# Loads of a two-layer graph kernel shared by SyncE's and ScalarE's queues

## The chip, the cores and the metric

One Trainium2 chip, one core of it. The metric is the device time of one execution in microseconds (us), lower is better. The kernel before takes 555.7 us, the median of three runs (555.45 to 555.91).

## What is computed

`adj` is a 4096 x 4096 matrix in fp32 (sparse in content, stored dense), `x` has 4096 rows of 128 features. Two layers follow one another:

```python
# layer 0, spectral: adj stands for the eigenvectors
coefs = exp(-evals * clip(t[0], 1e-8))[:, None]
x1 = layernorm(x + adj @ (coefs * (adj.T @ x)))
# layer 1, graph convolution with symmetric normalisation
d = adj.sum(axis=1) ** -0.5          # 0 where infinite
h = (d[:, None] * adj * d[None, :]) @ x1
out = layernorm(x1 + h @ W.T + b)
```

`adj` is thus needed three times: once transposed against x, twice as it is. It has 64 MB, more than the on-chip memory holds, so it is read from HBM three times, some 201 MB.

## The kernel before, in words

**Tiles and passes.** The three products are three passes over `adj`. A *unit* is a 128 x 2048 block of it in fp32, 1 MB; a pass has 64 units, so the kernel has 192, numbered u = 0 to 191. Pass 0 (u < 64) computes adj.T @ x, pass 1 (64 to 127) the second product of layer 0, pass 2 the product of layer 1. Node rows go in groups of four tiles of 128; pass 0 spends eight units on each group.

**The work on one unit.** To multiply fp32 precisely, every operand is split in a high part (fp32r) and the rest, the low part. A unit goes through four stations:

1. SyncE issues its load into one of ten buffers `raw` (lines 183 to 194). Before it loads unit u it waits until the low part of unit u - 10 is made, since that was the last reader of the buffer.
2. ScalarE makes `high` from `raw` (`split_high`, lines 239 to 252), six buffers; in pass 0 the same instruction sums rows, and a short second one reads the sum. It waits for the load, and for TensorE to be done with unit u - 6.
3. VectorE makes `low` from `raw` and `high` (`split_low`, line 566), five buffers; it waits for TensorE to be done with unit u - 5.
4. TensorE does 12 matmuls of 128 x 512 per unit (lines 388 to 403 in pass 0, 430 to 444 later): four of the high part with x's high part, four of the high part with x's low part, and four of the low part (line 402 in pass 0), which are the only ones that wait for VectorE.

**Pieces.** So that the start is quick, unit 0 comes in four pieces and units 1 to 7 in two halves (a, b in this text: 3a is the first half of unit 3); each piece has a transfer and a split of its own. All other units come as one transfer of 128 rows of 8 KB.

**Queues.** There are two DMA queues in use, of SyncE (q1) and of ScalarE (q10). ScalarE's is used only at the very start: a tile of x (line 233) and every second piece of units 0, 1 and 2 (lines 234 to 237). All else is on SyncE's, in one list by hand (lines 202 to 215): the units in order; before each unit with u % 8 = 4 in pass 0 the 256 KB of x for the next group of tiles (line 181); before unit 40 the small inputs; before units 120 and 130 two 1 MB reloads of x (line 199); and at the end the stores. Each engine works its list in order, so an instruction that waits holds up all behind it.

**Beside the units** ScalarE splits x for each group, evacuates the eight PSUM banks after every pass (`evacuate`), scales and normalises rows; VectorE does the matching low parts, residuals and statistics; GpSimd a few powers. All this is fixed in place by hand between the units, in lists that name after which unit each step comes (lines 308 to 374 for ScalarE).

Of the kernel before, what the change touches and what calls it, by code (L numbers as in the profile page):

```python
# [5 lines left out]
def spectral_gcn_kernel(  # L6
# [4 lines left out]
    small: bass.AP,  # L11
    out: bass.AP,
):

# [17 lines left out]
    P = nc.NUM_PARTITIONS  # L34
# [3 lines left out]
    BANKS = 8  # L38
# [3 lines left out]
    UNIT = GROUP * BANK  # L42
    HALVES = N // UNIT
    HALF_BANKS = BANKS // HALVES
    PASS = TILES * HALVES
    UNITS = 3 * PASS
    LAST = PASS - BANKS
    RAWS = 10
# [6 lines left out]
    SMALL = 5 * BANKS  # L55
    HALVED = BANKS - 1
    SHARED = 3
    PAIRED = 4
    HALF = GROUP // 2
    HALF_BANK = BANK // 2  # L60
# [3 lines left out]
    order = [(g, k) for g in range(GROUPS - 2) for k in range(BANKS)]  # L64
    order += [(g, k) for g in (GROUPS - 2, GROUPS - 1) for k in range(BANKS - PAIRED)]
    order += [(g, k) for k in range(BANKS - PAIRED, BANKS) for g in (GROUPS - 2, GROUPS - 1)]
    ends = [2 * PASS + order.index((GROUPS - 1, k)) for k in range(BANKS)]
    ended_by = {u: k for k, u in enumerate(ends)}

    def pieces(u):  # L70
        return HALF_BANKS if u == 0 else 2 if u <= HALVED else 1

    def piece_cols(u, p):
        width = UNIT // pieces(u)
        return slice(p * width, (p + 1) * width)

    def through(u, p=None):

        return sum(pieces(v) for v in range(u)) + (pieces(u) if p is None else p + 1)

    ctx = ExitStack()
    with ctx:
        def sb(name, shape, dt=fp32):
            return ctx.enter_context(nc.sbuf_tensor(name, shape, dt))

        def sem(name):
            return ctx.enter_context(nc.semaphore(name))

        raw = [sb(f"raw{s}", [P, UNIT]) for s in range(RAWS)]
# [38 lines left out]
        raw_loaded = [[sem(f"raw_loaded{s}_{p}") for p in range(pieces(s))] for s in range(RAWS)]  # L128
        high_ready = sem("high_ready")
        low_ready = sem("low_ready")  # L130
# [38 lines left out]
        def tiles_of(g):  # L169
            return slice(g * GROUP, (g + 1) * GROUP)  # L170
# [4 lines left out]
        def group_tiles(ap):  # L175
            return ap.rearrange("p (m c) -> p m c", m=GROUP)

        @block.sync
        def _(sp):
            def load_x(g):  # L180
                sp.dma_start(nodes[:, tiles_of(g), :], group_tiles(x[g * P:(g + 1) * P, :])).then_inc(x_loaded[g], 16)

            def load(u):
                if u >= RAWS:
                    sp.wait_ge(low_ready, through(u - RAWS))
                pas, s = divmod(u, PASS)
                if pas == 0:
                    source = adj[s * P:(s + 1) * P, 0:UNIT]
                else:
                    row = s if pas == 1 else order[s][0] * BANKS + order[s][1]  # L190
                    source = adj_t[row * P:(row + 1) * P, :]
                for p in range(0, pieces(u), 2 if u < SHARED else 1):
                    cols = piece_cols(u, p)
                    sp.dma_start(raw[u % RAWS][:, cols], source[:, cols]).then_inc(raw_loaded[u % RAWS][p], 16)  # L194

            def reload_x(h):
                sp.wait_ge(stat_ready, GROUPS + (h + 1) * GROUPS // HALVES)
                groups = slice(h * GROUPS // HALVES, (h + 1) * GROUPS // HALVES)
                sp.dma_start(nodes.rearrange("p (g m) c -> p g (m c)", g=GROUPS)[:, groups, :],
                             x.rearrange("(g p) n -> p g n", p=P)[:, groups, :]).then_inc(x_back[h], 16)  # L200

            load(0)
            load(1)
            sp.dma_start(nodes[:, 1:GROUP, :], x[0:P, C:GROUP * C].rearrange("p (m c) -> p m c", m=GROUP - 1))\
                .then_inc(x_loaded[0], 16)
            for u in range(2, UNITS):
                if u < PASS and u % BANKS == 4 and u // BANKS + 1 < GROUPS:
                    load_x(u // BANKS + 1)
                if u == SMALL:
                    sp.dma_start(small_sb[:, :], small).then_inc(small_loaded, 16)  # L210
                if u == PASS + LAST:
                    reload_x(0)
                if u == PASS + LAST + RAWS:
                    reload_x(1)
                load(u)
            for k in range(BANKS - 1):
                sp.wait_ge(result_ready, k + 1)
                cols = slice(k * GROUP * C, (k + 1) * GROUP * C)
                sp.dma_start(group_tiles(out[:, cols]), nodes[:, tiles_of(k), :]).then_inc(stored, 16)
            for h in range(2):  # L220
                if h == 0:
                    sp.wait_ge(result_ready, BANKS)
                else:
                    sp.wait_ge(result_ready, BANKS + 1)
                    sp.wait_ge(last_normed, 1)
                first = LAST_TILE + h * HALF
                sp.dma_start(out[:, first * C:(first + HALF) * C].rearrange("p (m c) -> p m c", m=HALF),
                             nodes[:, first:first + HALF, :]).then_inc(stored, 16)
            sp.wait_ge(stored, 16 * (BANKS + 1))

        @block.scalar
        def _(act):
            act.dma_start(nodes[:, 0, :], x[0:P, 0:C]).then_inc(first_x_loaded, 16)
            for u in range(SHARED):
                for p in range(1, pieces(u), 2):
                    cols = piece_cols(u, p)
                    act.dma_start(raw[u][:, cols], adj[u * P:(u + 1) * P, cols]).then_inc(raw_loaded[u][p], 16)

            def split_high(u):
                for p in range(pieces(u)):  # L240
                    cols = piece_cols(u, p)
                    act.wait_ge(raw_loaded[u % RAWS][p], 16 * (u // RAWS + 1))
                    if u >= HIGHS and p == 0:
                        act.wait_ge(products_done, u - HIGHS + 1)
                    if u < PASS:
                        tile, h = divmod(u, HALVES)
                        act.activation(high[u % HIGHS][:, cols], raw[u % RAWS][:, cols], ACT.Copy,  # L247
                                       accum_out=row_parts[:, tile:tile + 1, h * HALF_BANKS + p])\
                            .then_inc(high_ready, 1)
                    else:  # L250
                        act.activation(high[u % HIGHS][:, cols], raw[u % RAWS][:, cols], ACT.Copy)\  # L251
                            .then_inc(high_ready, 1)

            def stat_high_part(G):
                pas, g = divmod(G, GROUPS)
                if pas == 0:
                    act.wait_ge(x_loaded[g], 16)
                elif pas == 1:
                    act.wait_ge(bank_read, g + 1)
                if G >= STATS:  # L260
                    act.wait_ge(products_done, (G - STATS + 1) * BANKS)
                source = scaled[:, :, :] if pas == 2 else nodes[:, tiles_of(g), :]
                act.activation(stat_high[G % STATS][:, :, :], source, ACT.Copy).then_inc(stat_high_ready, 1)
# [45 lines left out]
            act.activation(stat_high[0][:, 0, :], nodes[:, 0, :], ACT.Copy).then_inc(first_stat_high, 1)  # L309
            act.wait_ge(constants_ready, 1)  # L310
            split_high(0)
            split_high(1)
            act.wait_ge(x_loaded[0], 16)
            act.activation(stat_high[0][:, 1:GROUP, :], nodes[:, 1:GROUP, :], ACT.Copy).then_inc(stat_high_ready, 1)
            for u in range(2, PASS):
                split_high(u)
                if u == SMALL + 5:
                    act.wait_ge(decay_step, 2)
                    act.activation(coefs[:, :], decay[:, :], ACT.Exp).then_inc(coefs_ready, 1)
                if u % BANKS == 5 and u // BANKS + 1 < GROUPS:  # L320
                    stat_high_part(u // BANKS + 1)
# [485 lines left out]
```

## Time and profile before

| | before |
|---|---|
| median of three runs | 555.7 us |
| the profiled execution | 556.27 us, of it span 554.4 us |
| TensorE matmul busy | 541.7 us (98%) |
| VectorE busy | 498.8 us (90%) |
| ScalarE busy | 436.2 us (79%) |
| loads issued by SyncE in passes 1 and 2 | 128, 10.0 us to landing (median) |
| loads of whole units issued by SyncE in pass 0 | 56, 21.6 us to landing (median) |
| read from HBM | 205.67 MB |

The span is what the profile covers, the few tenths to two us around it belong to the start and end of the execution. Engines in the rows: PE is TensorE's matmul, PEld its weight load, DVE VectorE, ACT ScalarE, POOL GpSimd, SPq and ACTq the DMA issues of SyncE and ScalarE. "raw", "high", "low" are the buffers named above. An idle time in brackets is that of the engine just before the instruction, and behind the arrow stands what ended it. A matmul's busy time is modelled from its pipeline, so a busy TensorE may still lose some hundredths.

### The profile page before, as it was taken

How to read it: one execution, taken by the hardware profiler on the slowest of the kernel's cores; microseconds unless marked ns; L12 is line 12 of the kernel's file. 1: busy time of each engine (PE TensorE's matmuls, PEld its weight loads, DVE VectorE, ACT ScalarE, POOL GpSimd, SP SyncE). 2: the span in 40 equal slices, each digit the busy share in tenths (PEclk: the TensorE clock that was granted, in tenths of full speed). 3: DMA queues.
4: the chain of work that ended last, by engine and by line, in shares of the span. 5: the costliest groups of instructions: out<-in, count | busy, mean ns of one | idle time of the engine just before them, and what ended most of it. 6: DMA issues, size and time to landing. Idle time of an engine off the chain costs nothing.

```text
span 554.4 us, 6556 instructions
## 1 busy us (share of the span) xinstructions
PE 541.7 (98%) x2444; PEld 447.0 (81%) x2444; DVE 498.8 (90%) x472; ACT 436.2 (79%) x422; POOL 50.7 (9%) x26
## 2 busy tenths in 40 slices
PE   5999999999999999999999999999999999999995
PEld 3878888888888888888888888788888888888884
DVE  4979889899899899988888888998999999999996
ACT  5878878878878967777777677879888879889675
POOL 0000000000000000500000000220121120220353
PEclk9999999999999999999999999999999999999999
DMA  8999999999999999999999999988999999997012
GB/s 329 415 418 420 422 418 419 420 418 419 419 423 421 422 421 421 419 421 420 421 421 422 414 421 414 417 334 327 366 398 417 391 368 411 380 362 296 0 73 80
DMA packets 32911, 208.19 MB, mean 375 GB/s; under 512 B 3568, under 2 KB 4208, under 8 KB 9328
## 3 DMA queue, kind: packets, MB, share of 16 engines
q1 hardware_dynamic: 32160, 206.14, 91.5%
q10 hardware_dynamic: 720, 1.64, 0.8%
q8 instruction: 19, 0.31, 0.2%
q14 instruction: 12, 0.10, 0.0%
HBM read 205.67 MB, written 2.10 MB: 375 GB/s over the span
## 4 chain that ended last, share of the span: by engine, by line
PE 72%; DMA 18%; issue 3%; DVE 3%; SPq 2%; ACT 1%; POOLq 0%; POOL 0%; ACTq 0%
PE bank L442 21%; PE bank L433 21%; PE bank L436 21%; DMA raw<-in_adj_dram 15%; DMA raw<-in_adj_t_dram 4%; DVE low L566 2%; PE bank L402 2%; PE bank L393 2%; PE bank L398 2%; SPq L194 2%; PE bank L484 1%; PE bank L492 1%; ACT high L251 0%; ACT high L247 0%; PE bank L417 0%
## 5 line engine op out<-in xcount | busy, mean ns | idle before, releaser
L566 DVE TENSOR_TENSOR low<-raw,high 128x2048 fp32r<-128x2048 f32 (+2 forms) x202 | 437.8, 2185 | 42.3 <-ACT high L247 18.4
L251 ACT ACTIVATE high<-raw 128x2048 fp32r<-128x2048 f32 x128 | 243.2, 1915 | 59.3 <-PE bank L442 57.7
L247 ACT ACTIVATE high<-raw 128x2048 fp32r<-128x2048 f32 (+2 forms) x74 | 124.8, 1687 | 33.5 <-DMA raw<-in_adj_dram 32.7
L442 PE MATMUL bank<-low,stat_high 128*128 128x512 f32 x508 | 137.4, 392 | 0.0
L433 PE MATMUL bank<-high,stat_low 128*128 128x512 f32 x508 | 136.2, 390 | 0.0
L436 PE MATMUL bank<-high,stat_high 128*128 128x512 f32 x508 | 135.9, 389 | 0.0
L436 PEld LDWEIGHTS bank<-high,stat_high 128*128 128x128 f32 x508 | 95.4, 188 | 20.1
L433 PEld LDWEIGHTS bank<-high,stat_low 128*128 128x128 f32 x508 | 95.1, 188 | 19.9
L442 PEld LDWEIGHTS bank<-low,stat_high 128*128 128x128 f32 x508 | 94.3, 188 | 18.8
L393 PE MATMUL bank<-high,stat_high 128*128 128x512 f32 x248 | 69.1, 394 | 5.9 <-ACT high L247 5.9
L402 PE MATMUL bank<-low,stat_high 128*128 128x512 f32 x248 | 69.0, 393 | 0.2 <-DVE low L566 0.2
L398 PE MATMUL bank<-high,stat_low 128*128 128x512 f32 x248 | 68.6, 392 | 0.0
L543 POOL TENSOR_TENSOR rstd<-var_eps,minus_half 128x4 f32<-128x4 f32 x15 | 40.8, 2723 | 274.8 <-DVE var_eps L596 274.8
L393 PEld LDWEIGHTS bank<-high,stat_high 128*128 128x128 f32 x248 | 46.7, 189 | 16.2 <-issue 5.9
L402 PEld LDWEIGHTS bank<-low,stat_high 128*128 128x128 f32 x248 | 46.6, 189 | 11.8 <-DVE low L566 2.3
L398 PEld LDWEIGHTS bank<-high,stat_low 128*128 128x128 f32 x248 | 47.0, 189 | 9.8
L300 ACT ACTIVATE nodes<-nodes,shift,rstd 128x128 f32<-128x128 f32 x63 | 26.0, 482 | 3.1 <-DVE shift L600 2.3
L540 POOL TENSOR_TENSOR row_pow<-row_safe,minus_half 128x32 f32<-128x32 f32 x1 | 7.4, 7421 | 222.7 <-DVE row_safe L703 222.7
L277 ACT ACTIVATE evac<-bank 128x512 f32<-128x512 f32 x23 | 13.3, 593 | 11.1 <-PE bank L442 11.1
L290 ACT ACTIVATE scaled<-nodes,d_shift,d_rstd 128x128 f32<-128x128 f32 x32 | 13.1, 482 | 2.9 <-DVE d_shift L605 2.9
L591 DVE BATCH_NORM_STATS2 stats<-nodes 128x6 f32<-128x128 f32 x64 | 14.0, 280 | 0.1
L247 ACT ACTIVATION_READ_ACCUMULATOR high<-raw 128x1 f32 x74 | 13.6, 184 | 0.0
(60 smaller groups left out, 135.1 us busy)
## 6 DMA issues: line engine op xcount, KB each, us to landing
raw<-in_adj_t_dram SPq DMA_DIRECT2D x128, 1024.0 KB, 10.0
raw<-in_adj_dram SPq DMA_DIRECT2D x56, 1024.0 KB, 21.6
raw<-in_adj_dram SPq DMA_DIRECT2D x12, 512.0 KB, 13.2
nodes<-in_x_dram SPq DMA_DIRECT2D x2, 1024.0 KB, 11.9
nodes<-in_x_dram SPq DMA_DIRECT2D x7, 256.0 KB, 21.5
out_dram<-nodes SPq DMA_DIRECT2D x7, 256.0 KB, 2.0
raw<-in_adj_dram ACTq DMA_DIRECT2D x2, 512.0 KB, 9.0
raw<-in_adj_dram SPq DMA_DIRECT2D x2, 256.0 KB, 3.8
```

The costliest lines, as they stand in the source:

```text
L247: act.activation(high[u % HIGHS][:, cols], raw[u % RAWS][:, cols], ACT.Copy, accum_out=row_parts[:, tile:tile + 1, h * HALF_BANKS + p])\
L251: act.activation(high[u % HIGHS][:, cols], raw[u % RAWS][:, cols], ACT.Copy)\
L300: last = act.activation(rows, rows, ACT.Identity, bias=shift[:, c, m:m + 1], scale=rstd[:, c, m:m + 1])
L393: pe.matmul(psum[h * HALF_BANKS + q][:, :], s_high, a_high[:, cols], start=(tile == 0), stop=False)
L398: pe.matmul(psum[h * HALF_BANKS + q][:, :], s_low, a_high[:, cols], start=False, stop=False)
L402: mm = pe.matmul(psum[h * HALF_BANKS + q][:, :], s_high, a_low[:, cols], start=False, stop=False)
L433: pe.matmul(psum[k][:, :], s_low[:, m, :], a_high[:, cols], start=(g == 0 and m == 0), stop=False)
L436: pe.matmul(psum[k][:, :], s_high[:, m, :], a_high[:, cols], start=False, stop=False)
L442: mm = pe.matmul(psum[k][:, :], s_high[:, m, :], a_low[:, cols], start=False, stop=(g == GROUPS - 1 and m == GROUP - 1))
L543: pool.tensor_tensor(rstd[:, c, :], var_eps[:, c, :], minus_half[:, 0:GROUP], ALU.pow)\
L566: dve.tensor_tensor(low[u % LOWS][:, cols], raw[u % RAWS][:, cols], high[u % HIGHS][:, cols].bitcast(fp32), ALU.subtract).then_inc(low_rea ...
L591: last = dve.bn_stats(stats[:, c, m, :], nodes[:, g * GROUP + m, :])
```

## The change

Of the loads from unit 3 on, SyncE keeps the even ones and ScalarE gets the odd ones. SyncE's list stays as it is otherwise, with all loads of x on it. ScalarE issues the load of unit u + 7 right behind its split of an even unit u, and behind the split of unit 0 also those of units 3 and 5. Its load waits, as SyncE's does, for the low part of the unit ten before, which is u - 3. Units 3, 5 and 7 have two halves each, so ScalarE issues six half loads between the splits of units 0 and 1.

```diff
--- before.py
+++ after.py
@@ -11,6 +11,7 @@
     small: bass.AP,
     out: bass.AP,
 ):
+
 
 
 
@@ -55,6 +56,7 @@
     SMALL = 5 * BANKS
     HALVED = BANKS - 1
     SHARED = 3
+    AHEAD = 7
     PAIRED = 4
     HALF = GROUP // 2
     HALF_BANK = BANK // 2
@@ -175,6 +177,13 @@
         def group_tiles(ap):
             return ap.rearrange("p (m c) -> p m c", m=GROUP)
 
+        def source_of(u):
+            pas, s = divmod(u, PASS)
+            if pas == 0:
+                return adj[s * P:(s + 1) * P, 0:UNIT]
+            row = s if pas == 1 else order[s][0] * BANKS + order[s][1]
+            return adj_t[row * P:(row + 1) * P, :]
+
         @block.sync
         def _(sp):
             def load_x(g):
@@ -183,12 +192,7 @@
             def load(u):
                 if u >= RAWS:
                     sp.wait_ge(low_ready, through(u - RAWS))
-                pas, s = divmod(u, PASS)
-                if pas == 0:
-                    source = adj[s * P:(s + 1) * P, 0:UNIT]
-                else:
-                    row = s if pas == 1 else order[s][0] * BANKS + order[s][1]
-                    source = adj_t[row * P:(row + 1) * P, :]
+                source = source_of(u)
                 for p in range(0, pieces(u), 2 if u < SHARED else 1):
                     cols = piece_cols(u, p)
                     sp.dma_start(raw[u % RAWS][:, cols], source[:, cols]).then_inc(raw_loaded[u % RAWS][p], 16)
@@ -212,7 +216,8 @@
                     reload_x(0)
                 if u == PASS + LAST + RAWS:
                     reload_x(1)
-                load(u)
+                if u < SHARED or u % 2 == 0:
+                    load(u)
             for k in range(BANKS - 1):
                 sp.wait_ge(result_ready, k + 1)
                 cols = slice(k * GROUP * C, (k + 1) * GROUP * C)
@@ -236,6 +241,13 @@
                     cols = piece_cols(u, p)
                     act.dma_start(raw[u][:, cols], adj[u * P:(u + 1) * P, cols]).then_inc(raw_loaded[u][p], 16)
 
+            def load(u):
+                if u >= RAWS:
+                    act.wait_ge(low_ready, through(u - RAWS))
+                for p in range(pieces(u)):
+                    cols = piece_cols(u, p)
+                    act.dma_start(raw[u % RAWS][:, cols], source_of(u)[:, cols]).then_inc(raw_loaded[u % RAWS][p], 16)
+
             def split_high(u):
                 for p in range(pieces(u)):
                     cols = piece_cols(u, p)
@@ -250,6 +262,11 @@
                     else:
                         act.activation(high[u % HIGHS][:, cols], raw[u % RAWS][:, cols], ACT.Copy)\
                             .then_inc(high_ready, 1)
+                if u == 0:
+                    load(3)
+                    load(5)
+                if u % 2 == 0 and u + AHEAD < UNITS:
+                    load(u + AHEAD)
 
             def stat_high_part(G):
                 pas, g = divmod(G, GROUPS)
```

## Rows read from the trace of the kernel before

**Rows 1.** The page's totals.
```profile
span 554.4 us, 6556 instructions
...
PE 541.7 (98%) x2444; PEld 447.0 (81%) x2444; DVE 498.8 (90%) x472; ACT 436.2 (79%) x422; POOL 50.7 (9%) x26
```

**Rows 2.** Waits: engine, line, released by: us in total, times, longest us.
```profile
ACT high L251 <- PE bank L442: 57.7, 76, 1.3
ACT high L247 <- DMA raw<-in_adj_dram: 32.7, 53, 1.3
...
PE bank L393 <- ACT high L247: 5.9, 2, 5.6
...
PEld bank L402 <- DVE low L566: 2.3, 6, 0.6
```

**Rows 3.** Windows: stretch, us, busy by engine, TensorE's clock, DMA share, GB/s.
```profile
28.00:72.00 44.00, 43.82 (x192) 35.52 (x191) 38.24 (x19) 35.02 (x36) 0.00 (x0) 1.00 1.01 420
200.00:250.00 50.00, 50.00 (x222) 41.39 (x221) 46.44 (x28) 36.65 (x21) 7.42 (x1) 1.00 1.01 421
```

**Rows 4.** Three early transfers: issue (duration ns, start us), then time to landing.
```profile
L204 SPq DMA_DIRECT2D nodes<-in_x_dram x1: 432/432/432, 2.1 to 2.1; - x1
DMA to landing us min/median/max: 7.8/7.8/7.8
...
L237 ACTq DMA_DIRECT2D raw<-in_adj_dram x1: 453/453/453, 2.1 to 2.1; - x1
DMA to landing us min/median/max: 8.0/8.0/8.0
...
L237 ACTq DMA_DIRECT2D raw<-in_adj_dram x1: 580/580/580, 2.6 to 2.6; - x1
DMA to landing us min/median/max: 10.1/10.1/10.1
```

**Rows 5.** SyncE's loads issued from 5 to 16 us, and from 28 to 72.
```profile
L194 SPq DMA_DIRECT2D raw<-in_adj_dram x12: 432/902/2342, 4.8 to 15.9; - x12
...
L194 SPq DMA_DIRECT2D raw<-in_adj_dram x16: 327/328/473, 28.8 to 69.4; - x16
...
DMA to landing us min/median/max: 20.8/21.6/23.1
```

**Rows 6.** Timeline of the start: start us, us, instruction, [idle before it].
```profile
8.30 0.63 ACT L247 ACTIVATE high<-raw 128x512 fp32r<-128x512 f32 x1 [1.19 <-DMA raw<-in_adj_dram]
8.93 1.04 ACT L247 ACTIVATE high<-raw 128x1024 fp32r<-128x1024 f32 x1
...
12.49 1.06 ACT L247 ACTIVATE high<-raw 128x1024 fp32r<-128x1024 f32 x1 [0.82 <-DMA raw<-in_adj_dram]
...
13.79 0.70 PE L393 MATMUL bank<-high,stat_high 128*128 128x512 f32 x2 [0.29 <-ACT high L247]
```

**Rows 7.** Timeline of units 12, 20 and 28: split, low part, TensorE's first use.
```profile
39.51 1.92 ACT L247 ACTIVATE high<-raw 128x2048 fp32r<-128x2048 f32 x1 [0.99 <-DMA raw<-in_adj_dram]
...
41.55 2.29 DVE L566 TENSOR_TENSOR low<-raw,high 128x2048 fp32r<-128x2048 f32 x1 [0.70 <-ACT high L247]
...
43.90 1.20 PE L402 MATMUL bank<-low,stat_high 128*128 128x512 f32 x4
...
60.11 1.92 ACT L247 ACTIVATE high<-raw 128x2048 fp32r<-128x2048 f32 x1 [1.15 <-DMA raw<-in_adj_dram]
...
62.14 2.29 DVE L566 TENSOR_TENSOR low<-raw,high 128x2048 fp32r<-128x2048 f32 x1 [0.86 <-ACT high L247]
...
65.79 1.07 PE L402 MATMUL bank<-low,stat_high 128*128 128x512 f32 x4
...
80.67 1.92 ACT L247 ACTIVATE high<-raw 128x2048 fp32r<-128x2048 f32 x1 [1.14 <-DMA raw<-in_adj_dram]
...
82.71 2.29 DVE L566 TENSOR_TENSOR low<-raw,high 128x2048 fp32r<-128x2048 f32 x1 [0.86 <-ACT high L247]
...
87.55 1.07 PE L402 MATMUL bank<-low,stat_high 128*128 128x512 f32 x4
```

## The prediction

> **What bounds the kernel now.** I read the page's totals first, then the waits, then the landings and the timeline of the first 90 us. TensorE is busy 541.7 of 554.4 us [rows 1]. The windows say the same by stage: from 28 to 72 us, in pass 0, TensorE is idle 0.18 us; from 200 to 250 us not at all [rows 3]. The waits of TensorE are 5.9 us for the first split at the start, and 2.3 us in six pieces of weight loads for the low parts [rows 2]. So the span is: a start of 5.6 us, 192 units of 12 matmuls at 0.227 us (2.72 us a unit, read between neighbouring units in rows 7), the transposes and the tail. Nothing that the engines beside TensorE do counts, unless TensorE runs dry.
>
> Where it can run dry is pass 0. There ScalarE waits 32.7 us for DMAs [rows 2]: loads land every 2.49 us, as DMA is at its full share [rows 3], and TensorE takes 2.72, so its lead over the landings grows by 0.23 us a unit, less 0.6 us for each load of x (every eight units). I call slack the time from the end of VectorE's low part to TensorE's first use of it. Unit 12: landed by 39.5, low ready 41.55 + 2.29 = 43.84, used at 43.90: slack 0.06. Unit 20: landed by 60.1, ready 64.43, used 65.79: slack 1.36. Unit 28: landed by 80.7, ready 85.00, used 87.55: slack 2.55 [rows 7]. In pass 1 ScalarE waits for TensorE instead (57.7 us, rows 2), so loads are early there. The loss or gain is thus decided in pass 0.
>
> **The change, part by part.**
>
> *What is removed and what stays.* SyncE loses the loads of the 95 odd units from 3 to 191 at 0.33 us each [rows 5]. It only waits there, so that is worth nothing. The bytes are the same and the DMA engines were already full, so the rate of landing over all units stays 2.49 us. What changes is the order of landing, and the work of ScalarE.
>
> *The start.* After the split of unit 0 ScalarE issues six half loads (units 3, 5, 7) before it can dispatch unit 1. One half load took ScalarE 0.453 us [rows 4]; with a gap estimated at 0.03 that is 6 x 0.48 = 2.9 us. The last quarter of unit 0 starts at 8.30 [rows 6]. If the issues run beside that activation, unit 1 starts at 11.2, not at 8.93 [rows 6]: 2.3 us late; if they wait for its end, 2.9. Of this the 0.82 us that ScalarE waited for unit 2's data [rows 6] absorbs a part: unit 2 comes 1.5 (to 2.1) us late, and TensorE's first matmul of unit 2 waited for exactly that split (the 0.29 in rows 6). From there TensorE ran nearly dense, so 1.5 us late at unit 3. The bounds: nothing, if the six are hidden, and 6 x 1.0 us if they stall as SyncE's did between 5 and 16 us (0.902 median, 2.342 longest, rows 5). I take 1.5, since ScalarE's queue is nearly empty then.
>
> *The order of landing.* This is the larger term. Two queues were active together once, until ScalarE's last early transfer landed at 2.6 + 10.1 = 12.7 us [rows 4]. There the 192 KB of x on SyncE's queue (issued 2.1, landed 7.8 later: 9.9) ended with 512 KB on ScalarE's (2.1 + 8.0 = 10.1) [rows 4]; the four other pairs of that stretch, one of them 256 KB beside 512, end within 0.2 us of each other too. Each transfer is 128 rows, so 128 packets, of different size. The queues took turns packet by packet, not byte by byte: the small x transfer lasted as long as the large one beside it. So while both have work, landings come in pairs, one of each queue. A pair lasts as long as its bytes take at the rate of rows 3, 0.42 MB a us (0.41, by my estimate, while halves are moved): two halves of 4 KB packets 1.05 MB / 0.41 = 2.55 us; x (2 KB packets) beside a half 1.9; a half beside a full unit 3.7; two full units 2.10 MB / 0.42 = 5.0; x beside a full unit 3.1.
>
> Counting from 12.7 us, before which all is as now: 3a + x 14.6; 3b + 4a 17.2; 5a + 4b 19.7; 5b + 6a 22.3; 7a + 6b 24.8; 7b + 8 28.5; 9 + 10 33.5; 11 + x 36.6; 13 + 12 41.6; three more pairs of 5.0 to 19 + 18 at 56.5; 21 + x 59.7; 23 + 20 64.6; to 29 + 26 at 79.6; 31 + x 82.7; 33 + 28 87.7. Each x transfer rides on the even queue and costs a whole turn, in which an odd unit that nobody needs yet goes first.
> So unit 12 lands 2.1 us later than now, unit 20 4.5 and unit 28 7.0. Less the slacks: TensorE is 2.0, 3.1 and 4.5 us late. These don't add up, nor does the 1.5 of the start; the largest holds. At 28 the odd queue is three units ahead (29, 31, 33), and 35 is only issued once 28 is split, so SyncE's queue then has the engines alone: the lateness cannot grow, while the slack does. If load 33 comes too late to take its whole turn (its issue follows the split of 26, which lands only 3.1 us before), 28 is up to 1.5 us earlier and the 3.1 of unit 20 stays. I take the middle of 3.1 and 4.5: 3.8 us.
>
> *The rest.* ScalarE's 92 later issues add 0.33/2 = 0.17 us a unit to 1.92 + 0.18 in a 2.49 us cycle: hidden by its wait for DMA in pass 0 and for TensorE later. Without that cover it would be 92 x 0.33 = 30 us on ScalarE's stream. Its new wait (VectorE done with unit u-3) is behind its own split of u; in rows 7 VectorE was already done with unit u-1 when ScalarE's split of u ended, as it idled until then, so the wait holds nobody up. Behind it would stand the split of u+1. In pass 1 and 2 a load is issued seven units, 19 us, ahead of its split; the full queue of pass 0 needed 21.6 at the median [rows 5], and with TensorE pacing at 2.72 the queue is shorter. The two large x transfers of pass 1 (2 KB packets again) can hold an even unit up; ScalarE is then six units ahead, 16 us.
> Bounds for this part: 0 and 1 us; I take 0.
>
> One rule speaks against any gain here: the Trainium skill, "DMA: Bandwidth & Descriptors", section "Issuing engines are not separate DMA queues", says that transfers issued by several engines share the same 16 DMA engines, and that issuing from more of them saves only the issuing time. By it the sum would be 0, as SyncE's issuing isn't on the path. The DMA share of 1.01 in rows 3 with one queue agrees that there is no rate to win; that the order is harmless too is what rows 4 deny.
>
> **The sum.** 0 for the issuing saved, 1.5 at the start and 3.8 for the order, of which the larger holds: +3.8 us. The profiled execution took 556.3 us, so 560.1 under the profiler; the median of the three runs shown is 555.7, 0.6 lower, so the forecast for such runs is 559.5.
>
> **Rivals.**
> *A. Equal bytes, or an odd queue that stays short.* If the queues share by bytes, x costs 1.3 us of the even queue instead of 3.1, and units are at most 2 us late against the slacks: the start's 1.5 us decides. 555.7 + 1.5 = 557.2. For it: only that packets of the pass are 8 KB and the pairs I read are of smaller ones. Against: the pair in rows 4.
> *B. ScalarE is held by its issues.* If ring space is one for both queues, its loads stall by 1 us and more like SyncE's in rows 5. Half a stall a unit makes its cycle 2.1 + 0.5 = 2.6 > 2.49 and the start 6 us late: 562 or more. Against: SyncE's 16 issues from 28 to 72 us took 0.33 with 21 us of loads outstanding [rows 5], and ScalarE's queue will hold fewer.
> *C. No change.* By the rule above and with the six issues hidden and the order harmless: 555.7. It needs landings that stay in the order of the units although two queues take turns. Against: rows 4.
> *D. Faster.* Two queues keep the engines fuller and remove the waits for low parts, of which rows 2 show 2.3 us in all; about half lie after the start: 554.6. It decides from the point where unit 9 lands at 30.9 as now, and not at 33.5: the rate from 12.7 us on would have to be 14% higher, 0.47, where the full DMA moves 0.421 [rows 3], and the stretch with both queues showed no more.
>
> **How the numbers follow.** Forecast 0.62, A 0.16, B 0.07, C 0.09, D 0.06. The forecast's own spread is 558.3 to 560.6. The range, with A nearly in and B nearly out, is 556.9 to 561.0. A measurement of this kernel tells 0.2% (1.1 us) from no change. Slower: forecast, B and most of A, 0.82; same: C and the rest of A, 0.12; faster: 0.06.
>
> **What would show it.** Right: in the timeline six DMA issues of ScalarE between units 0 and 1, unit 1's split at about 11.2 us; TensorE waits after the x transfers (near 44, 66 and 90 us), odd units already landed when ScalarE waits for an even one; in pass 1 and 2 TensorE as dense as now. The ends of the same unit in both traces stand apart by about 1.5 us at unit 3, 2 at 12, 3 at 20, 4 at 30, and constant after. Wrong: a constant 1.5 us after unit 3 (A); ScalarE's issues over 0.6 us beyond the start (B); a unit 12 that lands before 40 (C, D); TensorE waits after 190 us, where I see none.

## The result, and the profile after

The changed kernel takes 560.62 us (median of four runs, 559.59 to 561.26), the kernel before 555.81: a ratio of 1.0083, 95% interval 1.0071 to 1.0095, so 4.8 us slower. The profiled execution took 560.31 us with a span of 558.5, 4.1 us more than the 554.4 of [rows 1]. The kernel's runs differ by 1.7 us among themselves, more than those of the kernel before (0.5), so a step of half a microsecond is read from traces here, not from times.

The page of the changed kernel: totals, then packets, MB and share of the two queues.

```profile
span 558.5 us, 6556 instructions
...
PE 543.1 (97%) x2444; PEld 447.0 (80%) x2444; DVE 495.7 (89%) x472; ACT 432.3 (77%) x422; POOL 50.7 (9%) x26
...
q1 hardware_dynamic: 18048, 106.52, 47.4%
q10 hardware_dynamic: 14832, 101.26, 44.7%
```

TensorE's busy time is what it was, 1.4 us more; the rest of the 4.1 us is idle time. The two queues carry nearly the same number of bytes, so the change does what it says.

The waits of the changed kernel (L259 and L263 are lines 247 and 251 of before, L410 and L419 are 393 and 402):

```profile
ACT high L263 <- PE bank L459: 57.7, 75, 1.3
ACT high L259 <- DMA raw<-in_adj_dram: 37.7, 23, 4.2
...
PE bank L410 <- ACT high L259: 8.6, 5, 5.6
...
PEld bank L419 <- DVE low L583: 3.3, 8, 0.6
```

ScalarE waits 37.7 us for loads of pass 0, where it was 32.7 [rows 2], but in 23 waits of up to 4.2 us, where there were 53 of up to 1.3. Loads come in clumps now. TensorE's wait for the split has grown from 5.9 to 8.6, that for low parts from 2.3 to 3.3.

Windows of the changed kernel (columns as in rows 3):

```profile
28.00:72.00 44.00, 41.95 (x178) 32.60 (x177) 34.39 (x18) 31.76 (x35) 0.00 (x0) 1.00 1.01 420
72.00:110.00 38.00, 37.30 (x163) 30.26 (x162) 32.63 (x17) 27.84 (x30) 0.00 (x0) 1.00 1.02 419
200.00:250.00 50.00, 50.00 (x222) 41.38 (x222) 46.87 (x31) 36.10 (x21) 7.42 (x1) 1.00 1.01 418
```

Between 28 and 72 us TensorE is idle for 2.05 us, where it was 0.18 [rows 3], then 0.70 us up to 110, and nothing at 200 to 250. The page's idle time is less than what a stop costs: a matmul's record lasts 0.39 us while the next one starts after 0.227, so some 0.16 us of every stop counts as busy. The time lost is therefore read from starts, in the table below. The DMA share is 1.01 and 420 GB/s, exactly as before: the same bytes at the same rate, in another order.

ScalarE's loads: the six at the start, then those of the rest of pass 0, with time to landing.

```profile
L249 ACTq DMA_DIRECT2D raw<-in_adj_dram x6: 335/453/456, 7.4 to 9.7; - x6
DMA to landing us min/median/max: 7.1/12.4/20.0
...
L249 ACTq DMA_DIRECT2D raw<-in_adj_dram x28: 334/334/339, 11.9 to 157.1; - x28
DMA to landing us min/median/max: 9.0/10.8/20.9
```

The six took 0.45 us each and the later ones 0.334: no stall on a full queue. The later odd loads land in 10.8 us at the median, where SyncE's even ones of pass 0 take 21.5 (medians of the page) and all took 21.6 before [rows 5]. An odd load that was issued later is there long before its even neighbour.

The timeline at the start, and around units 8, 12, 20 and 28:

```profile
10.19 1.06 ACT L259 ACTIVATE high<-raw 128x1024 fp32r<-128x1024 f32 x1 [2.09 <-issue]
12.70 1.04 ACT L259 ACTIVATE high<-raw 128x1024 fp32r<-128x1024 f32 x1
...
29.68 1.06 ACT L259 ACTIVATE high<-raw 128x1024 fp32r<-128x1024 f32 x1 [2.60 <-DMA raw<-in_adj_dram]
30.88 0.73 PE L410 MATMUL bank<-high,stat_high 128*128 128x512 f32 x2 [1.10 <-ACT high L259]
...
41.76 1.92 ACT L259 ACTIVATE high<-raw 128x2048 fp32r<-128x2048 f32 x1 [1.27 <-DMA raw<-in_adj_dram]
...
64.80 1.92 ACT L259 ACTIVATE high<-raw 128x2048 fp32r<-128x2048 f32 x1 [4.21 <-DMA raw<-in_adj_dram]
66.94 1.16 PE L410 MATMUL bank<-high,stat_high 128*128 128x512 f32 x4 [0.56 <-ACT high L259]
...
87.81 1.92 ACT L259 ACTIVATE high<-raw 128x2048 fp32r<-128x2048 f32 x1 [4.21 <-DMA raw<-in_adj_dram]
89.96 1.16 PE L410 MATMUL bank<-high,stat_high 128*128 128x512 f32 x4 [0.55 <-ACT high L259]
...
92.20 1.19 PE L419 MATMUL bank<-low,stat_high 128*128 128x512 f32 x4 [0.16 <-DVE low L583]
```

The split of unit 1 starts at 10.19 instead of 8.93 [rows 6], after 2.09 us in which ScalarE was only issuing. Unit 7's second half lands at 29.68 (25.9 before) and TensorE stands until 30.88. Units 20 and 28 are the large ones: ScalarE has waited 4.2 us for each, the odd units behind them are in the buffers already, so it splits 21 and 29 without a wait. TensorE stands 0.56 and 0.55 us at the split of 20 and 28 and once more, shortly (0.16 at unit 28), at the low part. In the table each of the two units costs it some 1.3 us. Against the kernel before [rows 7], unit 12 lands 2.2 us later, unit 20 4.7 and unit 28 7.1.

The start of TensorE's work on a unit, changed kernel less kernel before, read from both timelines:

| unit | 1 | 2 | 3 | 7 | 8 | 12 | 20 | 22 | 28 | 30 | 62 | 63 | 191 |
|---|---|---|---|---|---|---|---|---|---|---|---|---|---|
| us later | 1.3 | 0.8 | 0.45 | 0.46 | 2.3 | 2.3 | 3.0 | 3.5 | 4.2 | 4.8 | 4.8 | 4.1 | 4.1 |

At the start one trace is a thin measure. Four other traces here are of kernels that start as the kernel before does (the odd loads shared from unit 41 and from unit 71 on, units 8 and 9 in halves, x left out of the kernel before): TensorE starts unit 3 at 15.97 to 16.67 us in them, at 16.91 in the kernel before's trace and at 17.36 in the changed kernel's. By unit 13 the first three are within 0.12 us of the kernel before again, so the later columns do not depend on this.

All of the loss is made by unit 30, at 96 us. The 0.7 us that come back are at the end of pass 0. In the kernel before TensorE stood before its first transpose there:

```profile
180.88 0.66 PE L484 MATMUL bank<-identity,evac 128*128 128x128 f32 x4 [0.47 <-ACT evac L277]
```

In the changed kernel, 4.8 us late by then, it found ScalarE's copy of the bank ready:

```profile
185.04 0.60 PE L501 MATMUL bank<-identity,evac 128*128 128x128 f32 x4
```

### The profile page after: what moved, and what is told of

It is laid out like the page before. It is cut to its first block, busy times and chain, and to the rows that moved or that the text cites. A ratio compares the mean times of both kernels' runs of the same rounds, so it can differ in the third digit from the quotient of the medians.

```text
span 558.5 us, 6556 instructions
## 1 busy us (share of the span) xinstructions
PE 543.1 (97%) x2444; PEld 447.0 (80%) x2444; DVE 495.7 (89%) x472; ACT 432.3 (77%) x422; POOL 50.7 (9%) x26
## 4 chain that ended last, share of the span: by engine, by line
PE 80%; DMA 13%; DVE 3%; issue 1%; ACT 1%; POOL 1%; ACTq 1%; POOLq 0%; DVEq 0%
PE bank L459 20%; PE bank L453 20%; PE bank L450 20%; DMA raw<-in_adj_dram 13%; PE bank L419 6%; PE bank L410 5%; PE bank L415 5%; DVE low L583 2%; PE bank L509 1%; PE bank L501 1%; ACT high L259 1%; POOL rstd L560 1%; ACTq L249 0%; PE bank L430 0%; PE bank L434 0%
## 5 line engine op out<-in xcount | busy, mean ns | idle before, releaser
L263 ACT ACTIVATE high<-raw 128x2048 fp32r<-128x2048 f32 x128 | 243.1, 1914 | 60.0 <-PE bank L459 57.7
L259 ACT ACTIVATE high<-raw 128x2048 fp32r<-128x2048 f32 (+2 forms) x74 | 123.9, 1678 | 39.9 <-DMA raw<-in_adj_dram 37.7
L410 PE MATMUL bank<-high,stat_high 128*128 128x512 f32 x248 | 69.5, 395 | 8.6 <-ACT high L259 8.6
L419 PE MATMUL bank<-low,stat_high 128*128 128x512 f32 x248 | 69.4, 395 | 0.6 <-DVE low L583 0.3
L410 PEld LDWEIGHTS bank<-high,stat_high 128*128 128x128 f32 x248 | 46.7, 190 | 20.1 <-issue 7.8
L419 PEld LDWEIGHTS bank<-low,stat_high 128*128 128x128 f32 x248 | 46.3, 189 | 12.7 <-DVE low L583 3.3
L259 ACT ACTIVATION_READ_ACCUMULATOR high<-raw 128x1 f32 x74 | 13.6, 184 | 0.0
## 6 DMA issues: line engine op xcount, KB each, us to landing
raw<-in_adj_dram SPq DMA_DIRECT2D x28, 1024.0 KB, 21.5
raw<-in_adj_dram ACTq DMA_DIRECT2D x28, 1024.0 KB, 10.8
```

What stands on the lines that cost most here:

```text
L410: pe.matmul(psum[h * HALF_BANKS + q][:, :], s_high, a_high[:, cols], start=(tile == 0), stop=False)
L419: mm = pe.matmul(psum[h * HALF_BANKS + q][:, :], s_high, a_low[:, cols], start=False, stop=False)
```

## The experiments

The theories that the expectations name: T, the queues take turns packet by packet and so change the order of landing; S, ScalarE's issuing costs, at the start or in its stream; L, the odd loads are issued too late; Q, the second queue costs in itself; E, the queues share the bytes equally.

**Which stretch makes the loss?** The odd loads go to ScalarE's queue only from unit 41 on; a second kernel does it from unit 71 on.

```diff
-                if u < SHARED or u % 2 == 0:
+                if u < FIRST or u % 2 == 0:      # FIRST = 41, or 71
                     load(u)
...
-                if u == 0:
-                    load(3)
-                    load(5)
-                if u % 2 == 0 and u + AHEAD < UNITS:
+                if u % 2 == 0 and FIRST <= u + AHEAD < UNITS:
                     load(u + AHEAD)
```

> SyncE issues all loads up to unit 40, ScalarE the odd ones from 41 on, seven ahead. The start is that of the kernel before. T: where ScalarE's empty queue joins, units 41, 43 and 45 overtake even and odd units that SyncE issued before them, by up to 7.5 us, and the slack there is only 3.4 to 4.5 us: TensorE is 2 to 4 us late around unit 40 to 44, +1.5 to +3.3 us in the end. S (start): 0. L: the slack of 19 us of lead is enough here: 0.

Measured: 559.89 us, ratio 1.0074 (1.0059 to 1.0089). The start is untouched and 4.2 us are lost all the same, more than theory T's 1.5 to 3.3. Units 38 and 40 in its trace:

```profile
110.51 1.92 ACT L260 ACTIVATE high<-raw 128x2048 fp32r<-128x2048 f32 x1 [1.82 <-DMA raw<-in_adj_dram]
118.73 1.91 ACT L260 ACTIVATE high<-raw 128x2048 fp32r<-128x2048 f32 x1 [3.04 <-DMA raw<-in_adj_dram]
...
120.88 1.17 PE L408 MATMUL bank<-high,stat_high 128*128 128x512 f32 x4 [1.60 <-ACT high L260]
```

Unit 41 landed at 104.9 us and unit 43 at 112.2, ahead of unit 40 at 118.7 (112.5 in the kernel before) though SyncE had issued 40 before: TensorE waits 1.60 us at once, and is 3.1 us late from unit 41 on. No x transfer landed from the first of these loads to unit 40, so none is needed for this; the empty queue that joins is enough. Theory S, that the start is the cost, falls. The run time lost, 4.2 us, is more than the 3.2 of the profiled span: the profiled execution of the kernel before lies 0.5 us above the median of its runs, and this one 0.4 below its own.

> SyncE issues all loads up to unit 70, ScalarE the odd ones from 71 on. T: overtaking is the same, but the slack is 7 to 10 us by then: no change, within 0.1% of the kernel before. S (stream): the 61 issues in ScalarE's stream cost up to 61 x 0.33 = 20 us if nothing hides them; 0 if they are hidden. L: no change.

Measured: 556.64 us, ratio 1.0015 (1.0006 to 1.0025). In its trace the 61 issues leave TensorE 0.15 us later than in the kernel before from unit 63 on. So passes 1 and 2 carry little of the loss, issues in ScalarE's stream are hidden there, and two queues in use cost by themselves no more than that (theory Q). The median is 0.9 us over the kernel before, somewhat more than the 0.1% that T allowed; the one trace doesn't show these 0.9, and their cause stays open.

**Does the start count?** The kernel before, with six tiny transfers in place of the six half loads:

```diff
+                if u == 0:
+                    for i in range(6):
+                        act.dma_start(probe[:, i * 8:(i + 1) * 8], x[0:16, 0:8]).then_inc(probed, 16)
```

> The kernel before, with six tiny transfers (512 bytes each, unused) issued by ScalarE between units 0 and 1, where the changed kernel issues six half loads. All loads stay in SyncE's queue and order. If the issues at the start count for the whole time (theory S): +1.3 us or more, as unit 1 is split that much later. Theory T: unit 1's split 1.3 us late, unit 3 about 0.5 us late, and nothing of it left after unit 12, whose matmuls wait for the landing in the kernel before in any case: 0 in the end.

Measured: 556.39 us, ratio 1.0010 (1.0001 to 1.0019). In the trace the split of unit 1 starts at 10.85, 1.9 us late; TensorE is 1.9 us late at unit 1, 1.1 at unit 3, 0.45 from unit 9, 0.1 after pass 0 and nothing at the end (the span is 554.4 again). The delay is absorbed where the kernel before waits anyway: 0.8 us by unit 3, 0.55 between units 8 and 9, 0.4 at the end of pass 0; unit 12, which I had named, takes nothing. The 0.6 us of the median are not in every execution. Five of the ten, with a mean granted clock of TensorE of 0.997 to 0.999, took 555.34 to 556.17 us, as the kernel before does; the other five, at 0.993 and 0.994, took 556.61 to 557.06. The 21 executions of the kernel before that ran beside them were all at 0.996 to 0.999. The profiled one is of the first kind, so where the clock fell in the others isn't shown.

**Turns by packet, or equal bytes?** The changed kernel, with each odd unit from ScalarE in two column halves, so in packets of 4 KB:

```diff
-                for p in range(pieces(u)):
-                    cols = piece_cols(u, p)
+                for p in range(2):
+                    cols = slice(p * UNIT // 2, (p + 1) * UNIT // 2)
                     act.dma_start(raw[u % RAWS][:, cols], source_of(u)[:, cols])...
```

> The changed kernel, but ScalarE loads each odd unit from 9 on as two column halves, so with packets of 4 KB in place of 8 KB, in two transfers. Bytes, order of issue and rivals' causes are the same. Theory T (turns by packet): beside an 8 KB queue the odd queue gets a third of the rate, two turns of 3.7 us for each odd unit, so the odd units are late, by up to the four units that the even queue may lead (10 us), less slack: +6 to +12 us. Theory E (the queues share the bytes equally): no change from the changed kernel, +4.8.

Measured: 564.85 us, ratio 1.0160 (1.0145 to 1.0176), 9.1 us. Its trace, SyncE's loads of units 12 and 14 (issue, then time to landing), and the splits of units 9 and 11:

```profile
L198 SPq DMA_DIRECT2D raw<-in_adj_dram x1: 328/328/328, 17.4 to 17.4; - x1
DMA to landing us min/median/max: 20.9/20.9/20.9
...
L198 SPq DMA_DIRECT2D raw<-in_adj_dram x1: 328/328/328, 22.6 to 22.6; - x1
DMA to landing us min/median/max: 19.5/19.5/19.5
...
36.87 1.91 ACT L261 ACTIVATE high<-raw 128x2048 fp32r<-128x2048 f32 x1 [3.58 <-DMA raw<-in_adj_dram]
45.33 1.91 ACT L261 ACTIVATE high<-raw 128x2048 fp32r<-128x2048 f32 x1 [4.56 <-DMA raw<-in_adj_dram]
```

Units 12 and 14 land at 17.4 + 20.9 = 38.3 and 22.6 + 19.5 = 42.1: an even megabyte in 3.8 us, where two 8 KB queues gave 5.0. Beside each of them the odd queue got one half, and units 9 and 11 come at 36.9 and 45.3, unit 11 7 us after the even unit 12. A turn is a packet, whatever its size. Equal bytes (theory E and rival A) would have kept the pace of the changed kernel, and fall by these landings. The 9.1 us as such are a weaker sign, as they aren't the order of landing alone. TensorE's granted clock was at 0.50, its lower level of 1.2 GHz, in two stretches of this trace:

```profile
13.80:17.20 3.40, 3.40 (x9) 2.65 (x9) 3.40 (x4) 3.03 (x6) 0.00 (x0) 0.50 1.03 410
47.90:51.30 3.40, 3.40 (x9) 2.68 (x9) 3.40 (x2) 1.58 (x3) 0.00 (x0) 0.50 1.01 410
```

Before the first TensorE had stood idle for 1.48 us (until 12.31), before the second for 2.06 and 2.17 (until 38.93 and 47.38). In each it started nine matmuls, which take 2.04 us at 0.227: up to 1.4 us each. In the changed kernel's trace the clock was at 1.00 from 9.9 to 556 us, so its own loss has no such part.

**Are the x transfers the cause?** The changed kernel and the kernel before, each without the x loads of groups 2 to 7 in pass 0 (they use group 1's rows there):

```diff
-                if u < PASS and u % BANKS == 4 and u // BANKS + 1 < GROUPS:
+                if u == 4:
                     load_x(u // BANKS + 1)
...
-                    act.wait_ge(x_loaded[g], 16)
+                    act.wait_ge(x_loaded[min(g, 1)], 16)
```

> The changed kernel without the 256 KB loads of x for groups 2 to 7 in pass 0 (groups 2 to 7 use group 1's rows there, so the output is another). Nothing else changes: same loads, same issues, same queues. Theory T (each x transfer costs the even queue a turn): the steps at units 20 and 28 go, TensorE stays 2.3 us late from unit 8 on, and this kernel takes 1.4 to 2.3 us more than the kernel before with the same six loads left out. Theory L (odd loads issued too late) and theory S (ScalarE's issuing): the whole +4.8 stays between the two.

> The kernel before without the same six loads of x (groups 2 to 7 use group 1's rows in pass 0), as the measure for the run above. All theories: the 0.16 us wait at unit 12 goes, nothing else depends on these 1.5 MB, so 0 to -0.3 us.

Measured: 560.21 and 555.29 us, ratios to the kernel before 1.0071 (1.0053 to 1.0089) and 0.9991 (0.9982 to 1.0000). The difference is 4.9 us, not the 1.4 to 2.3 that I expected; by the number alone theories L and S had it right. (The second kernel gained 0.5 us, where I had said 0.3 at most.) The steps at units 20 and 28 are gone as theory T said (TensorE's delay is constant from unit 13 on), but it is 5.0 us late at unit 12 already. The splits of units 9, 11 and 13, and the load of unit 11:

```profile
35.13 1.92 ACT L259 ACTIVATE high<-raw 128x2048 fp32r<-128x2048 f32 x1 [1.93 <-DMA raw<-in_adj_dram]
41.59 1.92 ACT L259 ACTIVATE high<-raw 128x2048 fp32r<-128x2048 f32 x1 [2.56 <-DMA raw<-in_adj_dram]
46.58 1.93 ACT L259 ACTIVATE high<-raw 128x2048 fp32r<-128x2048 f32 x1 [1.08 <-DMA raw<-in_adj_dram]
...
L249 ACTq DMA_DIRECT2D raw<-in_adj_dram x1: 334/334/334, 18.8 to 18.8; - x1
DMA to landing us min/median/max: 22.8/22.8/22.8
```

Now the odd units are the late ones: unit 11 lands at 41.6, where it did at 36.5 before and at 38.5 in the changed kernel. It was issued at 18.8 and then stood 22.8 us in ScalarE's queue, so the issue was not its delay; SyncE's queue was one unit further, and stays so, as nothing holds it back. In the changed kernel the x transfer before unit 12 had held the even side back by a turn and let the odd side catch up. The x transfers move the lag from one side to the other: at unit 12 that helps, at 20 and 28 it costs. S falls by the runs from unit 41 and with the six issues, and L is tested below.

**x through a third queue.** The changed kernel with the x loads issued by GpSimd, each behind a wait for a split of ScalarE:

```diff
-                if u < PASS and u % BANKS == 4 and u // BANKS + 1 < GROUPS:
-                    load_x(u // BANKS + 1)
...
+            for g in range(1, GROUPS):
+                pool.wait_ge(high_ready, through(max(0, (g - 1) * BANKS - 3)))
+                pool.dma_start(nodes[:, tiles_of(g), :], group_tiles(x[g * P:(g + 1) * P, :])).then_inc(x_loaded[g], 16)
```

> The changed kernel, but the seven 256 KB loads of x in pass 0 go through GpSimd's queue instead of SyncE's. Theory T (the queues take turns by packets, so each x transfer costs the even queue a whole turn and an odd unit goes ahead): TensorE is about 2.3 us late by unit 10 and does not fall further behind at units 20 and 28, so about +1.6 us on the kernel before at the end (0.7 us were given back at the end of pass 0 in the changed kernel) instead of +4.8. Theory S (what costs is ScalarE's issuing, at the start and in its stream): the issues are the same, so +4.8 stays. Theory L (odd loads are issued too late, seven units ahead instead of ten): +4.8 stays too.

Measured: 562.42 us, ratio 1.0120 (1.0104 to 1.0135). The forecast missed by 5 us. As in the run above, the steps at 20 and 28 are gone and the odd side is late: unit 7 lands at 32.2 (29.7 in the changed kernel) and unit 11 at 42.4; TensorE is 6.0 us late at unit 10 and no later after. With three queues in turn this run doesn't tell what the third one adds.

**How far ahead ScalarE issues.** The changed kernel with AHEAD = 3 (only unit 3 at the start), and with AHEAD = 5 (units 3 and 5 at the start):

```diff
-    AHEAD = 7
+    AHEAD = 3      # or 5
...
                 if u == 0:
-                    load(3)
-                    load(5)
```

> The changed kernel with ScalarE issuing unit u+3 behind the split of an even u, in place of u+7, and only unit 3's two halves between units 0 and 1. T: an odd unit can be at most one ahead of its turn, so an even one is late by at most one turn of 2.5 us; TensorE 2.4 us late at most, +1.7 us in the end, so faster than the changed kernel by 3 us. L: loads issued still later, so slower than the changed kernel, beyond +4.8. S: two issues at the start in place of six, the same in the stream: between 0 and +0.5 if the start is the cost, +4.8 if the stream is.

Measured: 560.65 us, ratio 1.0090 (1.0073 to 1.0107), as slow as with seven, where T had said 3 us faster. ScalarE's loads issued from 10 to 60 us:

```profile
L249 ACTq DMA_DIRECT2D raw<-in_adj_dram x11: 334/335/452, 12.4 to 56.1; - x11
DMA to landing us min/median/max: 7.8/10.4/12.1
```

They land 7.8 to 12.1 us after their issue, as the queue before them is short or empty, and three units are just 7.5 us of landings: unit 7 lands at 30.8, unit 11 (it stands behind the split of 8 in ScalarE's list and was issued at 31.0) at 41.4. TensorE is 4.8 us late at unit 12 and no later after. Here theory L is right, and the cap on the lead does as T says: no even unit lands over 1.0 us later than in the kernel before, up to unit 64. Each cause was real; I had counted one.

> The changed kernel with ScalarE issuing unit u+5 behind the split of an even u, in place of u+7: at most three odd loads wait in its queue. T: the odd queue can lead by two units, not three, so the steps at units 8 and 20 stay (3.5 us late) and the one at unit 28 goes: about 1.2 us faster than the changed kernel, +3.3 to +3.6. L: each odd load is issued 5 us later, so slower than the changed kernel.

Measured: 558.59 us, ratio 1.0055 (1.0038 to 1.0072), 2.0 us faster than seven ahead where L said slower. The split of unit 20 and TensorE's work on unit 29:

```profile
63.70 1.92 ACT L259 ACTIVATE high<-raw 128x2048 fp32r<-128x2048 f32 x1 [4.13 <-DMA raw<-in_adj_dram]
...
90.88 1.07 PE L409 MATMUL bank<-high,stat_high 128*128 128x512 f32 x4
```

Unit 20 still comes 3.6 us later than before [rows 7] and costs 0.4 us. The step at unit 28 is gone: TensorE stands 2.4 us behind the kernel before at unit 29 and at unit 62. The steps before it are smaller than forecast, 1.4 us at unit 8 and 0.7 between 9 and 22 in place of 3.5 together; this trace has unit 7 at 29.1 and unit 20 at 63.7, 0.6 and 1.1 us earlier than the changed kernel's, and I did not test why.

**Both queues, units in order.** Each unit as two column halves, SyncE the first, ScalarE the second, seven ahead:

```diff
+                if u > HALVED:
+                    sp.dma_start(raw[u % RAWS][:, 0:UNIT // 2], source[:, 0:UNIT // 2])...   # ScalarE: the other half
-                if u % 2 == 0 and u + AHEAD < UNITS:
+                if u + AHEAD < UNITS:
```

> Two queues, but each unit comes as two column halves, one by SyncE and one by ScalarE, so that both queues hold the units in the same order. Theory T: units land in their order; what is left is the x transfers, each of which holds SyncE's half back by one turn (1.9 us) while slack grows by only 0.17 to 0.23 us a unit: between +1 and +3 us. Theory Q (using the second queue costs in itself, whatever the order): +4.8 or more, since ScalarE issues twice as often as in the changed kernel.

Measured: 566.47 us, ratio 1.0196 (1.0182 to 1.0210), the slowest of all; T's +1 to +3 missed by 8 us. Two stretches of its trace:

```profile
28.00:72.00 44.00, 42.34 (x180) 32.79 (x179) 34.80 (x18) 31.54 (x34) 0.00 (x0) 1.00 1.03 408
100.00:150.00 50.00, 49.85 (x219) 40.61 (x218) 43.56 (x23) 38.80 (x41) 0.00 (x0) 1.00 1.03 407
```

TensorE is 4.8 us late by unit 44, and then loses 5.3 us more at the end of pass 0, where ScalarE waits for the load of unit 66 until 187.0 us (178.4 before) before it copies the banks that the transposes need. TensorE stands 4.1 us there, and right after it the granted clock is at 0.50 from 190.1 to 193.5 us, which is in these 5.3 too. The rate is 407 to 408 GB/s in place of 420 [rows 3], which is 2.56 us a unit: by unit 66 that alone makes 4.6 us. The run does not tell the effect of order from that of the smaller packets, so it decides nothing between T and Q; as a way to save the change it fails.

**A way to win at the start.** Units 8 and 9 of the kernel before in two halves each:

```diff
-    HALVED = BANKS - 1
+    HALVED = 9
```

> The kernel before, with units 8 and 9 also loaded and split in two halves. In the kernel before TensorE waits for the low part of unit 8 (0.6 us between units 8 and 9) and 0.16 at unit 12. With halves TensorE can begin unit 8 about 2 us earlier, so the wait of 0.6 us goes; the extra instructions cost ScalarE and VectorE 0.1 to 0.2 us a unit. -0.3 to -0.6 us. If unit 12 binds anyway (it waits for its landing): 0.

Measured: 555.91 us, ratio 1.0004 (0.9995 to 1.0012). In the trace TensorE gains 0.6 us between units 7 and 9, and has given 0.8 back by unit 13, whose landing is not earlier. No version here that computes the same beats the kernel before.

## Why the prediction was right or wrong

**What bounds it, and where: right.** TensorE bounds, the loss lies in pass 0, and passes 1 and 2 run as before. The kernel that shares only from unit 71 on puts the rest at 0.15 us in its trace and 0.9 in its median; I had taken 0, with a bound of 1.

**The start: the issues were sized right, the point they start from was not fixed, and the weight was right.** I took unit 1 2.3 us late and units 2 and 3 1.5; the trace shows 1.3, 0.8 and 0.45. From the split of unit 0's last quarter to that of unit 1 it is 2.81 us (7.38 to 10.19), where it was 0.63, so the issues cost 2.2 as forecast. But that quarter landed at 7.4 us in this execution and at 8.3 in the kernel before's; over all traces here it is 7.2 to 8.3. Against the four other unchanged starts unit 3 is 0.7 to 1.4 us late. I had read one execution's landing as fixed. That the start would not add to the later steps held: with the six issues alone nothing is left in the profiled span, and 0.1% (0.01% to 0.19%) in the times, which stands in the executions with a lower granted clock.

**Turns by packet: right.** Read from one stretch of 12 us [rows 4], and confirmed by the run with 4 KB packets, where halves of the odd side and whole even units landed one for one. The pairs alone would also fit turns of several rows, as each transfer has 128 of them. The packet records of the changed kernel's trace settle it: strung together on the 16 DMA engines, each packet behind the one that ended as it began, they change queue at some nine of ten steps between 50 and 53 us.

**The table of landings: right in its large terms, off in the first.** Forecast for units 12, 20 and 28: 2.1, 4.5 and 7.0 us late; measured 2.2, 4.7 and 7.1. But I paired 7b with unit 8 from start to end (both at 28.5). In fact SyncE's queue, with x issued at 3.1 us instead of 4.3, was half a turn ahead, unit 8's 8 KB packets already ran beside 7a, and 7b landed at 29.7. So the step of the forecast that failed is the first, and of the same size by luck: it came at unit 8 (2.3 us), by an odd half behind an even unit, and not at unit 12 (2.0), by x. Unit 12 did land 2.2 us late behind x, but TensorE was 2.3 late by then and lost nothing more.

**The largest holds, without adding: right.** TensorE's delay follows max(lateness less slack): 2.3, then 3.0 to 3.5, then 4.2 to 4.8, and no more once the odd side has no load left to lead with.

**The sum: too small by one choice.** I stood between 3.1 and 4.5 because load 33 might miss its turn. It did not: it was issued at 79.7 and landed at 89.5, and unit 28 came at 87.8. That is the upper end, 4.5, and 0.3 more: unit 28 landed 0.1 us later than forecast, its low part was used 4.65 us late (92.20 against 87.55 [rows 7]), and TensorE lost another 0.13 us in its restart before unit 29. Against it stands 0.7 us given back at the transposes after pass 0, which I did not foresee. In the profiled span that makes 4.1 of 3.8 forecast; in the medians 4.8, as the profiled execution lies 0.5 us above the median in the kernel before and 0.3 below it in the changed one.

**The words for the cause: too narrow.** I wrote that each x transfer costs the even side a turn, which is so; as the cause of the loss it is half the matter. Without the x transfers the loss is as large, with the odd side as the late one. What costs is that two queues which take turns drift apart by one to three units, in either direction, while the slack is smaller than that: below 2.6 us in the first 90 us here, and still only 3.4 at unit 40, where the queue that joined there made unit 40 land 6.2 us late.

**The rivals.** A (equal bytes) fell by the 4 KB run, B (ScalarE held by its issues) by the durations of 0.334 us, C (order harmless) by the clumped landings, D (a higher rate) by the 420 GB/s in both windows. The rate is 420 GB/s before and after, so nothing was won there, and the time moved all the same with the order of landing. The rule of the Trainium skill ("DMA: Bandwidth & Descriptors", "Issuing engines are not separate DMA queues") that more issuing engines save only issue time agrees on the rate. The same page, in "Queues, rings and completion order", says that each DMA engine goes round its queues packet by packet; the 3.8 and 5.0 us turns agree. It puts a typical packet at some 9 to 17 descriptors. Here a turn was one packet of the profile, which is one row of 4 or 8 KB, and the measurement decides.

## What to carry to other kernels

Splitting a stream of loads over two queues moves no more bytes when the DMA engines are full; it gives up the order of landing, because the queues take turns by packet and not by need. Before such a change, write out the pairs of landings from both queues, with packet sizes, against the slack of each consumer; any transfer on one side only (here 256 KB of x every eight units) shifts that side by a whole turn. If two queues are wanted anyway, share them only where the slack exceeds the lead that the buffers allow (from unit 71 on, 0.15%), and keep the lead of either side short but above the time to landing (of the three tried, five units ahead lost 2.8 us, seven 4.8, three 5.0). And compare landings at the start over several executions: here the same load landed up to 1.0 us apart in kernels with the same start.

## What the runs showed of the hardware

- Turns are counted in packets of one row, and the two queues alternated packet by packet: an 8 KB queue beside a 4 KB queue moved a megabyte in 3.8 us, beside another 8 KB queue in 5.0.
- A stream of 4 KB packets on both queues ran at 407 to 408 GB/s, of 8 KB packets at 420.
- A DMA issue in ScalarE's stream took 0.334 us for 128 rows of 8 KB, and 0.45 for halves of 4 KB rows in a burst. The first two of six ran beside the activation that was dispatched before them (the burst began at 7.39 us, that activation at 7.38); only what stood behind them waited.
- TensorE's granted clock was 1.00 from 9.9 to 556 us in the changed kernel's trace. It was at 0.50 for 3.4 us twice in the trace with 4 KB packets and once in that with both queues in order, each time after idle stretches of TensorE (1.5 to 4.1 us), and nine matmuls of 128 x 512 were started in such a stretch of the former where fifteen fit at 0.227.
